# Delta rule on one Trainium2 core: square sums on the array's quarters, and the four 512-column projections of a step each on its own between small products

**Profiler page.** How to read it: one execution, slowest core, us unless ns; L and a number is a source line. 1 busy time by engine, 2 the same in 40 slices (tenths; PEclk the granted TensorE clock), 3 DMA queues, 4 the chain that set the end, 5 groups by cost and what they waited for, 6 DMA issues and landing times. The chain is left out here.

```text
span 5253.4 us, 171720 instructions
## 1 busy us (share of the span) xinstructions
PE 4061.1 (77%) x68604; PEld 3253.1 (62%) x68604; DVE 2979.3 (57%) x8041; ACT 1785.2 (34%) x4061; POOL 2663.1 (51%) x3000
## 2 busy tenths in 40 slices
PE   4679964664179888889898898889897769588685
PEld 2434444553157777777777777767775469577685
DVE  5832277655645655656556565555565554488723
ACT  4722232442023333333333333333333135311163
POOL 2310017514456665666666566666664251377644
PEclk8989986786579998999999999999998879799797
DMA  0030004653000000000000000000000056300154
GB/s 22 3 135 0 0 4 127 184 168 105 15 17 10 13 11 10 13 10 13 11 10 13 11 11 13 11 12 11 11 13 11 1 184 237 109 1 1 58 185 123
DMA packets 129671, 248.79 MB, mean 47 GB/s; under 512 B 24672, under 2 KB 60657, under 8 KB 127345
## 3 DMA queue, kind: packets, MB, share of 16 engines
q1 hardware_dynamic: 98224, 178.93, 10.8%
q0 software_dynamic: 16384, 33.59, 2.2%
q10 hardware_dynamic: 14400, 26.22, 1.4%
HBM read 178.89 MB, written 59.77 MB: 45 GB/s over the span
## 5 line engine op out<-in xcount | busy, mean ns | idle before, releaser
L2596 POOL TENSOR_TENSOR e_kd<-e_kd,e_tail 128x512 f32<-128x512 f32 x325 | 369.1, 1136 | 575.3 <-PE psum L2703 562.8
L2733 PE MATMUL psum<-e_T,e_N 64*64 64x32 f32 x10400 | 403.4, 231 | 65.3 <-remote 63.2
L2733 PEld LDWEIGHTS psum<-e_T,e_N 64*64 64x64 f32 x10400 | 367.3, 147 | 117.9 <-issue 110.5
L2703 PE MATMUL psum<-e_kd,e_k 64*64 64x64 f32 x10400 | 415.7, 235 | 2.3 <-issue 1.7
L729 POOL DMA_INDIRECT m_back<-m_rows_out,m_idx x256 | 254.4, 994 | 302.0 <-DVEq L1169 127.8
L2703 PEld LDWEIGHTS psum<-e_kd,e_k 64*64 64x64 f32 x10400 | 368.3, 147 | 7.3 <-issue 1.1
L723 POOL DMA_INDIRECT rows_in<-xn,m_idx x256 | 256.2, 1001 | 146.2 <-issue 76.2
L2754 PE MATMUL psum<-e_Z,e_TT 64*64 64x32 f32 x8320 | 302.2, 223 | 28.8 <-DVE e_Z L3106 22.6
L840 PE MATMUL psum<-m_rowsT,m_w 128*128 128x128 f32 x2304 | 319.2, 298 | 3.1 <-DVE m_h L1145 2.3
L840 PEld LDWEIGHTS psum<-m_rowsT,m_w 128*128 128x128 f32 x2304 | 306.7, 214 | 5.0 <-DVE m_h L1145 2.3
L3106 DVE COPY e_Z<-psum 64x256 f32<-64x256 f32 x325 | 135.8, 418 | 305.8 <-PE psum L2733 305.6
(11 more groups left out here) (460 smaller groups left out, 10849.6 us busy)
## 6 DMA issues: line engine op xcount, KB each, us to landing
m_w<-in_m_w SPq DMA_DIRECT2D x88, 516.0 KB, 5.8
m_w<-in_m_w SPq DMA_DIRECT2D x224, 129.0 KB, 2.3
m_rows<-rows_in SPq DMA_DIRECT2D x100, 256.0 KB, 3.8
m_rows_out<-m_out ACTq DMA_DIRECT2D x100, 256.0 KB, 2.1
m_w<-in_m_w SPq DMA_DIRECT2D x88, 259.0 KB, 3.7
e_w<-in_e_w SPq DMA_DIRECT2D x66, 321.0 KB, 2.9
rows_in<-xn SPq DMA_DIRECT2D x6, 2048.0 KB, 23.7
m_wd<-in_m_wd SPq DMA_DIRECT2D x3, 2048.0 KB, 8.2
```

The lines of the kernel that those rows point to most:

```text
L2596: return g.tensor_tensor(both_odd(dst[:], m), both_odd(src[:], m), gate.unsqueeze(1).broadcast_to((P, 2, nb, m)), ALU.mult)
L2703: r = pe.matmul(c.psum[half(h), G_, chunk(u)], keys[half(h), chunk(u)], both_odd(gated[half(h), :, chunk(u)], 1 << l), start=True, stop=True)
L2733: r = pe.matmul(c.psum[half(1 - h), Z_, u * HC:(u + 1) * HC], N[half(h), l - 1, chunk(u)], even(T[half(h), chunk(u)], 1 << l), start=True, ...
```

**Timings so far.**

| | us |
|---|---|
| median of three runs | 5245.73 |
| lowest, highest | 5245.05, 5253.82 |
| the profiled execution | 5255.62 |
| its span | 5253.4 |
| TensorE matmul busy in the span | 4061.1 (77%) |
| VectorE busy | 2979.3 (57%) |
| GpSimd busy | 2663.1 (51%) |
| ScalarE busy | 1785.2 (34%) |

**Reference program.**

```python
q = (h @ q_w).reshape(bsz, seq, H, DK)
k = (h @ k_w).reshape(bsz, seq, H, DK)
v = (h @ v_w).reshape(bsz, seq, H, DV)
q = q / (jnp.linalg.norm(q, axis=-1, keepdims=True) + EPS)
k = k / (jnp.linalg.norm(k, axis=-1, keepdims=True) + EPS)
alpha = jax.nn.sigmoid(h @ alpha_w + alpha_b).reshape(bsz, seq, H, DK)
beta = jax.nn.sigmoid(h @ beta_w + beta_b)

def step(s, inp):
    qt, kt, vt, at, bt = inp
    s = s * at[..., None]
    u = jnp.einsum('bhd,bhdv->bhv', kt, s)
    s = s + bt[..., None, None] * (kt[..., None] * (vt - u)[..., None, :])
    out = jnp.einsum('bhdv,bhd->bhv', s, qt)
    return (s, out)
...
y = tm(outs)
y = y * jax.lax.rsqrt(jnp.mean(y * y, axis=-1, keepdims=True) + EPS) * head_norm_w
y = y.reshape(bsz, seq, H * DV)
```

**Modification.** The sums of squares of `square_sums` and `head_sums` were products of all 128 rows with 128 columns; each becomes four products of 64 rows and 64 columns, one in each quarter of the array. Their results lie in two banks of PSUM, so VectorE reads two parts and adds them. The four projections (queries, keys, two gates), issued before in two pairs, are issued one at a time at four places. The product `diagonal` goes ahead of `cross_t`. The first carry of a step on GpSimd is split so that its queries and gated keys do not wait for ScalarE's copy of the keys, and ScalarE makes its copies at the start of a step in another order.

```diff
-    su = st.sb("su", [P, TB, 2])
+    su, sums = st.sb("su", [P, TB, 2]), st.sb("sums", [P, 4 * TB])
+    sums_read = s("sums_read")
-    k_free, kd_free, even_ready, kn_free = s("k_free"), s("kd_free"), s("even_ready"), s("kn_free")
+    k_free, kd_free, even_ready, kn_free, kd_read = s("k_free"), s("kd_free"), s("even_ready"), s("kn_free"), s("kd_read")
...
             tail_products()
             with g.Fori(0, LAST + 1) as i:
                 ch.reset()
+                g.wait_ge(kd_read, 1)
+                g.sem_clear(kd_read)
+                carry_kq(0, kd, kdn)
                 g.wait_ge(k_free, 1)
                 g.sem_clear(k_free)
-                carry_k(0, kn)
-                carry_kq(0, kd, kdn).then_inc(lv_ready, 1)
+                carry_k(0, kn).then_inc(lv_ready, 1)
                 ch.link(g.tensor_copy(tail[:], tailn[:]))
                 carry(1)
                 g.sem_inc(kn_free, 1)
...
                 g.sem_inc(gx_fwd, 1)
                 carry_k(LEVELS, k).then_inc(ks_done, 1)
                 carry_kq(LEVELS, kdH, kd).then_inc(kdh_done, 1)
-                g.tensor_copy(tH[:], tails(LEVELS + 1)).then_inc(kd_free, 1)
+                ch.link(g.tensor_copy(tH[:], tails(LEVELS + 1)))
+                g.sem_inc(kd_free, 1)
+            g.wait_ge(kd_read, 1)
+            g.sem_clear(kd_read)
             g.wait_ge(hs_free, 1)
             g.sem_clear(hs_free)
 
...
                     pe.matmul(c.psum[half(h), O_, block(t)], S[half(h), :], kdH[half(h), 1, block(t)],
                               start=True, stop=False, skip_group_check=True)
 
-            def project_qk():
+            def project_q():
 
                 pe.wait_ge(w_ready, 16)
                 pe.sem_clear(w_ready)
                 pe.wait_ge(hs_ready, 1)
                 pe.sem_clear(hs_ready)
-                for n in range(2):
-                    r = pe.matmul(c.ps[Q_ + n][:], W[:, n * P:(n + 1) * P], hs[:], start=True, stop=True)
-                r.then_inc(qk_ps, 1)
+                pe.matmul(c.ps[Q_][:], W[:, 0:P], hs[:], start=True, stop=True)
+
+            def project_k():
+
+                pe.matmul(c.ps[K_][:], W[:, P:2 * P], hs[:], start=True, stop=True).then_inc(qk_ps, 1)
+
+            def sums_by_head(of, at, t, done):
+                for bank, other in ((X_, 0), (K_, 1)):
+                    for h in range(2):
+                        a = 1 - h if other else h
+                        r = pe.matmul(c.psum[half(a), bank, 2 * at:2 * at + 2], of[half(h), chunk(2 * t + a)], hm[half(h), :],
+                                      start=True, stop=True)
+                        if done:
+                            r.then_inc(done, 1)
 
             def square_sums():
 
...
                 pe.sem_clear(sq_ready)
                 for n in range(2):
                     for t in range(TB):
-                        at = 2 * (n * TB + t)
-                        r = pe.matmul(c.ps[X_][:, at:at + 2], sq[:, n, block(t)], hm[:], start=True, stop=True)
-                r.then_inc(ss_ps, 1)
-
-            def project_gates():
-
-                for n in range(2):
-                    r = pe.matmul(c.ps[Q_ + n][:], W[:, (2 + n) * P:(3 + n) * P], hs[:], start=True, stop=True)
-                r.then_inc(ab_ps, 1)
+                        sums_by_head(sq[:, n, :], n * TB + t, t, ss_ps if n * TB + t + 1 == 2 * TB else None)
+
+            def project_gate(n):
+                if n:
+                    pe.wait_ge(sums_read, 1)
+                    pe.sem_clear(sums_read)
+                pe.matmul(c.ps[Q_ + n][:], W[:, (2 + n) * P:(3 + n) * P], hs[:], start=True, stop=True).then_inc(ab_ps, 1)
 
             def key_norms():
 
...
                 pe.wait_ge(y_ready, 1)
                 pe.sem_clear(y_ready)
                 for t in range(TB):
-                    r = pe.matmul(c.ps[X_][:, 2 * t:2 * t + 2], ysq[:, block(t)], hm[:], start=True, stop=True)
-                r.then_inc(sy_ps, 1)
+                    sums_by_head(ysq, t, t, sy_ps if t + 1 == TB else None)
 
             def output():
 
+                pe.wait_ge(sums_read, 1)
+                pe.sem_clear(sums_read)
                 pe.wait_ge(bv_read, 1)
                 pe.sem_clear(bv_read)
                 for t in range(TB):
...
                         r = pe.matmul(c.psum[half(h), X_, chunk(u)], k[half(h), chunk(u)], eye[half(h), :], start=True, stop=True)
                 r.then_inc(ke_ps, 1)
 
-            project_qk()
+            project_q()
+            project_k()
             square_sums()
-            project_gates()
+            project_gate(0)
+            project_gate(1)
             key_norms()
             pe.wait_ge(kq_pe, 1)
             pe.sem_clear(kq_pe)
...
             pe.wait_ge(bv_read, 1)
             pe.sem_clear(bv_read)
             pe.sem_inc(out_ps, 1)
+            pe.sem_inc(ke_ps, 1)
+
             def step():
 
                 pe.wait_ge(kd_ready, 1)
                 pe.sem_clear(kd_ready)
                 gram(0, kn, kdn, nx_ready, gr0_ps)
                 cross_z()
+                diagonal()
                 cross_t()
-                diagonal()
                 pe.wait_ge(even_ready, 1)
                 pe.sem_clear(even_ready)
                 pe.wait_ge(lv_ready, 1)
...
                 t_step(1)
                 pe.wait_ge(out_free, 1)
                 pe.sem_clear(out_free)
-                project_qk()
+                project_q()
                 state_and_output(1)
+                project_k()
                 from_state(2)
                 z_and_gram(2)
                 square_sums()
                 t_step(2)
+                project_gate(0)
                 solve(2)
                 z_and_gram(3)
-                project_gates()
                 state_and_output(2)
+                project_gate(1)
                 from_state(3)
                 t_step(3)
                 solve(3)
...
             st.wait_loads(a)
             a.sem_inc(nx_ready, 1)
             a.sem_inc(t_ready, 1)
-            a.sem_inc(ket_ready, 1)
+            a.sem_inc(kd_read, 1)
             a.sem_inc(at_free, 1)
 
             def squares():
...
             def gate_alpha():
 
                 a.wait_ge(ab_ps, 1)
+                a.activation(al[:], c.ps[Q_][:], ACT.Sigmoid, bias=W[:, 5 * P:5 * P + 1]).then_inc(al_ready, 1)
+
+            def gate_beta():
+
+                a.wait_ge(ab_ps, 2)
                 a.sem_clear(ab_ps)
-                a.activation(al[:], c.ps[Q_][:], ACT.Sigmoid, bias=W[:, 5 * P:5 * P + 1]).then_inc(al_ready, 1)
-
-            def gate_beta():
                 a.activation(be[:], c.ps[K_][:], ACT.Sigmoid, bias=W[:, 5 * P + 1:5 * P + 2]).then_inc(be_ready, 1)
 
             def t_copy(l):
...
             gate_beta()
             a.sem_inc(bv_moved, 1)
             with a.Fori(0, LAST + 1) as i:
+                a.wait_ge(ke_ps, 1)
+                a.sem_clear(ke_ps)
+                a.activation(odd(k[:], 1), odd(kn[:], 1), ACT.Copy).then_inc(k_free, 1)
+                a.activation(flat(ket), c.ps[X_][:], ACT.Copy).then_inc(ket_ready, 1)
                 a.wait_ge(kd_free, 1)
                 a.sem_clear(kd_free)
-                a.activation(odd(k[:], 1), odd(kn[:], 1), ACT.Copy).then_inc(k_free, 1)
+                a.activation(both_even(kd[:], 1), both_even(kdn[:], 1), ACT.Copy).then_inc(even_ready, 1)
                 a.wait_ge(zx_ps, 1)
                 a.sem_clear(zx_ps)
                 a.activation(flat(ZX), c.ps[Z_][:, 0:TB * CH], ACT.Copy).then_inc(zx_ready, 1)
-                a.activation(both_even(kd[:], 1), both_even(kdn[:], 1), ACT.Copy).then_inc(even_ready, 1)
                 u_copy()
                 t_copy(0)
                 z_copy()
...
                 t_copy(4)
                 a.wait_ge(l5_act, 1)
                 a.sem_clear(l5_act)
-                a.activation(both_even(kdH[:], CH), both_even(kd[:], CH), ACT.Copy)
+                a.activation(both_even(kdH[:], CH), both_even(kd[:], CH), ACT.Copy).then_inc(kd_read, 1)
                 z_copy()
                 a.wait_ge(gx_fwd, 1)
                 a.sem_clear(gx_fwd)
...
                 a.activation(ATX[:].rearrange("p t (a b) j -> p t a b j", b=2)[:, :, :, 0, :],
                              AT[:].rearrange("p (t a j) -> p t a j", a=2, j=CH), ACT.Copy).then_inc(at_free, 1)
                 t_copy(5)
-                a.wait_ge(ke_ps, 1)
-                a.sem_clear(ke_ps)
-                a.activation(flat(ket), c.ps[X_][:], ACT.Copy).then_inc(ket_ready, 1)
+            a.wait_ge(ke_ps, 1)
+            a.sem_clear(ke_ps)
             a.wait_ge(kd_free, 1)
             a.sem_clear(kd_free)
+            a.sem_inc(ket_ready, 1)
 
         @block_.vector
         def _(v):
...
 
             def sums_in():
 
-                v.wait_ge(ss_ps, 1)
+                v.wait_ge(ss_ps, 4)
                 v.sem_clear(ss_ps)
-                v.tensor_copy(ssb[:].rearrange("p n t h -> p (n t h)"), c.ps[X_][:, 0:4 * TB]).then_inc(ss_ready, 1)
```

(14 more changed lines are left out.)

**Effect.** The edit saved 1.6% of the run time.

The changed kernel took 5161.27 us (5147.99 to 5166.18), the kernel before 5245.39 us (5236.94 to 5253.82). The ratio is 0.9836, with a 95% interval of 0.9811 to 0.986, so 84 us or 1.6% faster. The profiled execution took 5147.99 us and its span is 5145.8 us. It is 13 us under the median, and that of before is 10 us over its own, so the two traces lie 107.6 us apart and show the difference somewhat large. 101 us of it is in the loop of 65 steps: 2514.0 us before and 2413.1 us after, from the first product of the first step to the last of the last.

What follows compares the result with a forecast made beforehand. The prediction took TensorE to bound the loop: 0.85 + 0.6 + 0.5 + 0.6 - 0.6 = 1.95 us a step, 127 us in 65 steps, less a little, giving 5122 us, with a range of 5065 to 5195 us.

Steps and rivals of the forecast that it cites:

- The bound: Loop of 65 steps: TensorE's matmuls fill eight or nine tenths; the rest is short waits for copies from level to level.
- The square sums: In each step, 8 whole-array products (1.95 us) become 32 small ones (1.1 us): 0.85 us a step off TensorE's path.
- The head sums: Between two levels: they halve likewise but only fill the wait for the copy there, so nothing is counted.
- The filled waits: Projections fill waits for the state's copy (0.6 us) and ahead of level products (0.5); diagonal products fill the cross product's (0.6).
- The new wait ahead of the square sums: Keys' projection ends only 1.7 us ahead; ScalarE's squares and copies need 2.0 us and hand-overs: costs about 0.6 us.
- The way to the other side: Later keys' chain through roots holds up key norms, about 0.3 us a step net loss, 5265 us; chance of slower 0.07.
- A denser TensorE may be granted a lower clock: Over the loop: a lower granted clock as TensorE gets denser, one reason to take a little off the gain; no separate size.
- The sum: All terms of the loop together: 1.95 us a step, 127 us in 65 steps, less a little.

Runs made afterwards that it cites:

- places alone: The changed kernel with only the sums of squares put back as whole-array products in one bank, all changed places kept: 5240.80 us, ratio 0.9983 against the kernel before.

**Why the forecast had the sign right and the sum too large.**

**The main cause.** TensorE bounds the loop, and the change shortens its work: of 32.0 us a step (as at full clock) 30.8 us are left, about 77 us in 65 steps, nearly all from the sums on quarters (alone they bring it to 30.8 us, the places alone to 31.8 us). The time at 1.2 GHz fell from 321 to 188 us in the loop, worth about half of that, 67 us, if low time costs half of itself. Against it stand 40 us of new idle time. These are figures of two traces, which lie 107.6 us apart. The measured gain is 84 us (5245.39 to 5161.27 us). Neither half gets it alone: with the sums alone on quarters the kernel took 5251.5 us against 5249.2 us before, with the places alone 5240.8 us. The gain is in their combination, for two reasons that the runs show. With nothing to wait for ahead of them, the shorter sums make TensorE run out of instructions: its stream pauses for 95 us in all, against 32 us before, and 82 of the 85 pauses end 1.2 to 1.6 us after a transfer of instructions has landed. In the changed kernel a wait for the keys' copy stands ahead of the sums, and the pauses are 37 us. With the keys' projection put back directly behind the queries' that wait is gone, the pauses are 89 us and the kernel takes 5187.9 us. And the clock gains most with the gate projections apart: with the two side by side the low time is 264 us and the kernel takes 5201.7 us. Apart they gain little without the shorter sums, 304 us of low time against 321 us.

**The bound.** The forecast said that TensorE bounds the loop and that what is left is short waits. That held: idle time was 4.2 of 38.7 us a step.

**The square sums, 0.85 us a step off TensorE's path.** Their size was read well: without a pause 32 small products took about 1.0 us where 8 whole-array products took 1.88 us. In the changed kernel the term held. But it held under a condition that the forecast did not see. With the sums alone changed the kernel gained nothing (5251.5 us against 5249.2 us), since the stream of instructions did not keep up: 64 matmuls and 64 weight loads in 1.1 us, and then up to 2.1 us of standing still. The Trainium skill ("Runtime: NRT & Kernel Launch", section "Instruction fetch mechanics") says that an engine's instructions are refilled in blocks of 16 KiB, 256 instructions. The traces agree with the blocks: 80 of 84 distances between pauses are near multiples of 256, and the transfers on the instruction queue q8 have 16,384 bytes. The same section of the Trainium skill calls the cost of a block's boundary mostly hidden; here it was not, with 56.5 us inside the square sums alone, and the measurement decides.

The Trainium skill ("TensorEngine Tiling (Array Packing)", section "Key Properties") also says that different tiles can load weights and multiply in parallel. The trace agrees: 32 products over four quarters took about 1.0 us, as did the 16 products of the keys with the identity over two quarters (in the trace before, 0.96 us from their start to that of the next product).

**The head sums count for nothing.** Right. TensorE's idle time behind them rose from 0.01 to 0.46 us a step, which is about what they had been shortened by.

**The filled waits, 1.7 us a step.** This is the term that was mis-sized most: about 0.55 us came of it. The forecast had the single projections fill two waits for the state's copy (0.6 us) and about half of the waits ahead of the level products (0.5 us), and the diagonal products that ahead of the second cross product (0.6 us). Three of four waits closed at their place: the wait ahead of the third level's products fell from 0.44 us to zero, the second state copy's from 0.31 us to zero, the cross product's from 0.79 us to zero. The forecast took each as a gain, and did not follow what came to stand behind it. Of the cross product's 0.79 us, 0.44 us came back, since the next products then waited for VectorE to release their bank. The third state copy's wait, forecast to vanish, grew from 0.32 to 0.87 us: the state products now come earlier, and so wait behind 1.7 us of norms on VectorE, an order in which nothing had changed. So 0.44 + 0.31 + 0.35 us came, less 0.55 us. With VectorE's copy of the third state issued ahead of the norms the kernel took 5104.1 us, 57 us less. Idle time as a whole rose by 0.6 us a step, where the forecast had its waits fall by 1.1 us; 0.45 us of that rise is the wait behind the head sums, which their shorter work pays for.

**The new wait ahead of the square sums, 0.6 us.** It came, with 0.75 us. But it isn't simply a cost: without it the kernel was 27 us slower, since the pauses of the instruction stream rose from 37 to 89 us (56.2 of them inside the square sums, against 12.0) and the low time by 30 us.

**The way to the other side.** The forecast's rival was that the chain from the keys' projection through the roots would hold up the key norms and the kernel end at 5265 us. It did not: TensorE has no idle time ahead of the key norms in the changed kernel.

**A denser TensorE may be granted a lower clock.** The wrong way round. The clock was higher after the change (0.886 to 0.887 over the program, against 0.876 to 0.881), and it rose again, with the low time falling from 188 to 147 us, when a product of 384 columns was added to the wait ahead of the square sums. Before the change, as after it, the clock fell mostly 17 to 20 us into a step (47 of 61 falls and 34 of 46), right behind the square sums, which take two columns a product. That this is their cause is not shown: with wide work ahead of them half of the falls remained.

**The sum.** Forecast 127 us less a little, measured 84 us. With the measured sizes the forecast's own terms are 0.85 + 0.55 - 0.75 = 0.65 us a step, 42 us. Most of the rest is the clock, about 67 us by the traces, for which the forecast had no gain, only a small loss. Without it the kernel would have taken 5161 + 67 = 5228 us, or about 5214 us if the part of the clock is cut in the ratio of the medians' 84 us to the traces' 107.6 us. Both are estimates, and both lie above the range, which ends at 5195 us. So that the time fell into the range is luck: an overrated term and an unseen one offset each other.

**What stays open.** Why places alone gain so little of the clock (304 us of low time) while the changed kernel gains so much is not settled. Nor is what makes the clock fall behind the square sums. The pauses end with the arrival of instructions, but what decides when such a transfer starts, and so why it sometimes comes late, no run here shows.

**What to carry to other kernels.**

When one wide product is cut into many small ones, count the instructions as well as the time: a dense stretch that waits for nothing may stop at the boundary of a block of instructions, as it did here, and a wait ahead of such a stretch may cost less than its length: here the kernel was 27 us slower without it. When work is moved in front of a wait, look at what the other engine has queued ahead of the awaited copy, here three small operations on VectorE worth 57 us. And try two halves of a change together before dropping either: here they gave 0 and 8 us alone and 84 us together.

**What the runs showed of the hardware that I had not expected.**

- TensorE's instruction stream paused for 0.3 to 2.1 us with no semaphore to wait for, weight loads and matmuls alike, at distances of a multiple of 256 instructions (80 of 84 distances with the sums alone on quarters, 71 of 75 with the keys' projection put back, 65 of 65 with the wide product added). The pauses inside the square sums came in the same six of 13 steps in each of the five passes of the unrolled loop (30 of 31 with the sums alone changed, all 30 with the keys' projection put back).
- Such a pause ended 1.2 to 1.6 us after a transfer of 16,384 bytes on the instruction queue had landed: 471 of 483 pauses in the eight traces. Of TensorE's weight loads in general, 5 to 8 in a hundred started so long after one.
- A wait of 0.75 us ahead of such a stretch went with pauses in it of 12.0 us over the loop, where without it they were 56.2 us.
- An added product of 384 columns in each step cost nothing that could be measured (ratio 0.9807 against 0.9836, intervals overlapping), since it stood in a wait and the time at 1.2 GHz fell by 41 us.
- What the traces show agrees with low time costing half of itself: a step less its idle time and less half of its low time comes to 30.6 to 31.1 us in the five kernels with the sums on quarters and no added product, whose low time runs from 168 to 293 us, and to 31.8 and 32.0 us in the two with the old sums.
